# A Mamba and MoE layer on eight cores: z moved into the loop, near inputs on VectorE, other banks, another order ahead of the loop

## The edit

- Ahead of the loop: three warm-up products instead of five; the second half of conv_w is spread later and into post_bank; the deep tiles are normalized by GpSimd and transposed into bu[0]; the own x_dbl product goes into spread[0], half 1 first; the Silus of u follow in another order.
- z0 and z1 are products of the loop (step 1), their Silus follow the deep ones of u (step 7).
- The first group's window inputs are made by VectorE from near rows of B that TensorE spreads into bu[1]; before, GpSimd made them from a DMA's rows.
- The last part of the split of B and C is GpSimd's, and all three first spreads of B stand ahead of the deep convolution of half 1.
- Steps: deep decays 20 to 17, silu 5 to 7, logits 4 to 2, GpSimd's dt 10 to 12, VectorE's dt 9 to 11, the exponents' comparison from behind scan 29 to ahead of scan 30, the flag's product behind the first half of the output product.

```diff
-WARM_UP = 5
+WARM_UP = 3
...
-NEAR_ITEMS = ["raw_near", "raw", "conv0", "z0", "z1", "x_dbl_near", "dt_near", "x_dbl", "dt0", "dt1"]
-PRE_ITEMS = ["conv1", "dt0", "ffn1", "ffn3", "gate1", "gate3"]
-POST_ITEMS = ["conv0", "x_dbl", "dt1", "ffn0", "ffn2", "shared", "gatesT", "gate0", "gate2"]
+NEAR_ITEMS = ["raw_near", "raw", "conv0", "x_dbl_near", "x_dbl", "dt_near", "dt0", "dt1", "B_near"]
+PRE_ITEMS = ["conv1", "z1", "dt0", "ffn1", "ffn3", "gate1", "gate3"]
+POST_ITEMS = ["conv0", "z0", "x_dbl", "dt1", "ffn0", "ffn2", "shared", "gatesT", "gate0", "gate2"]
...
-PE_AT = {'x_dbl': 2, 'dt0': 4, 'dt1': 4, 'ffn0': 7, 'ffn1': 8, 'ffn2': 10, 'ffn3': 10, 'shared': 10, 'gatesT': 15, 'experts': (21, 21, 21, 21), 'flag': 30}
-ACT_AT = {'window1': 5, 'logits': 4, 'silu': 5, 'x_dbl': 10, 'dt': 13, 'window2': 15, 'gelu': 17, 'gates': 18, 'gatesT': 19, 'window3': 20}
+PE_AT = {'z0': 1, 'z1': 1, 'x_dbl': 3, 'dt0': 4, 'dt1': 4, 'ffn0': 7, 'ffn1': 7, 'ffn2': 10, 'ffn3': 10, 'shared': 10, 'gatesT': 14, 'experts': (21, 21, 21, 21)}
+ACT_AT = {'window1': 5, 'logits': 2, 'silu': 7, 'x_dbl': 10, 'dt': 13, 'window2': 15, 'gelu': 17, 'gates': 18, 'gatesT': 19, 'window3': 17}
 PE_FIRST = {'gate0': 16, 'gate1': 16, 'gate2': 17, 'gate3': 17}
-DVE_AT = {'route': 5, 'dt': 9, 'asked': 29, 'gate': (18, 18, 20, 21)}
-POOL_AT = {'window1': 2, 'window2': 5, 'gating': 12, 'dt': 10, 'window3': (11, 13, 14, 16, 17), 'last_c': 24}
+DVE_AT = {'route': 5, 'dt': 11, 'asked': 30, 'gate': (18, 18, 20, 21)}
+POOL_AT = {'window1': 2, 'window2': 5, 'gating': 12, 'dt': 12, 'window3': (13, 14, 15, 16, 17), 'last_c': (22, 24)}
 DEEP_ROWS_AT = 4
...
-        W_INPUTS = [DC * (g + 1) for g in range(NEAR_GROUPS)] + [DC * NEAR_GROUPS + DEEP_STATES]
+        W_INPUTS = [0] + [DC * g for g in range(1, NEAR_GROUPS)] + [DC * (NEAR_GROUPS - 1) + DEEP_STATES]
...
-            spread_B_near(slice(0, len(GROUPS[0])), "B_near_in0")
...
+            pool.wait_ge(S["rstd_done"], 3)
+            for n in DEEP_TILES:
+                pool.tensor_scalar(normed(n), x_tok[:, n, :], mv[:, n, 0:1], rstd[:, n:n + 1],
+                                   ALU.subtract, ALU.mult).then_inc(S["deep_normed"], 1)
...
+            def gate_last_c(h):
+
+                n = NS - 1
+                pool.wait_ge(C_in[n % C_SLOTS // PAIR], 16 * (n // C_SLOTS + 1))
+                pool.wait_ge(S["pre_drained"], pre("z1"))
+                pool.wait_ge(S["post_drained"], post("z0"))
+                pool.tensor_tensor(soft[:, h, :], zs[:, h, :], C_all[:, n % C_SLOTS, :], ALU.mult).then_inc(S["last_c_gate"], 1)
...
-                first = 2 * (k - POOL_AT["gating"])
-                for part in range(first, first + 2):
+                first = 3 * (k - POOL_AT["gating"])
+                for part in range(first, first + 3):
...
+            pool.wait_ge(S["BC_mid"], 1)
+            pool.wait_ge(S["diag_done"], DC)
+            pool.tensor_tensor(split_BC[LOW:P, :], rest_BC[LOW:P, :], split_BC[LOW:P, :], ALU.subtract).then_inc(S["BC_split"], 1)
+            pool.wait_ge(S["BC_split"], 1)
...
-            pool.wait_ge(S["w_dtu_done"], 1)
-            pool.wait_ge(S["B_near_in0"], 16)
-            window_inputs(0)
...
+                if k == POOL_AT["last_c"][0]:
+                    pool.wait_ge(S["w_scanned"], DC + len(GROUPS) - 1)
+                    gate_last_c(0)
...
-            act.wait_ge(S["conv_w_spread"], 2)
-            act.activation(conv_w_all[:, KCONV * P:], pre_bank[:, :], ACT.Copy).then_inc(S["conv_w_copied"], 1)
...
-            act.wait_ge(S["near_filled"], near("conv0"))
-            act.activation(u[:, 0, OWN], bu[0][:, :], ACT.Silu, bias=conv_b[:, 0:1]).then_inc(S["u_done"], 1)
             act.wait_ge(S["pool_tapped"], 2 * KCONV - 1)
             act.activation(u[:, 0, NEAR], convolved[:, 0:NW], ACT.Silu, bias=conv_b[:, 0:1]).then_inc(S["u_near_done"], 1)
             act.wait_ge(S["tapped"], 2 * KCONV)
             act.activation(u[:, 1, OWN], convolved[:, DC * NW:], ACT.Silu, bias=conv_b[:, 1:2]).then_inc(S["u_done"], 1)
-            for h in range(DC):
-                act.wait_ge(S["near_filled"], near("z%d" % h))
-                act.activation(zs[:, h, :], (post_bank, pre_bank)[h][:, :], ACT.Silu).then_inc(S["zs_done"], 1)
+            act.wait_ge(S["near_filled"], near("conv0"))
+            act.activation(u[:, 0, OWN], bu[0][:, :], ACT.Silu, bias=conv_b[:, 0:1]).then_inc(S["u_done"], 1)
             act.preload_act_table_set("natural_log_exp_and_others")
...
-            softplus_log(soft_near[:, :, :], 1)
             act.wait_ge(S["near_filled"], near("x_dbl"))
             act.wait_ge(S["split_zeroed"], 1)
-            act.activation(split_BC[MID:P, :], bu[0][MID:P, :], ACT.Copy).then_inc(S["BC_high"], 1)
+            act.activation(split_BC[MID:P, :], spread[0][MID:P, :], ACT.Copy).then_inc(S["BC_high"], 1)
             act.wait_ge(S["x_dbl_done"], 2)
             act.activation(split_BC[0:2 * NS, :], x_dbl[0:2 * NS, OWN], ACT.Copy).then_inc(S["BC_high"], 1)
-            act.wait_ge(S["xT_done"], 4)
-            act.activation(xnT[:, 0:4 * P], spread[0][:, :], ACT.Copy).then_inc(S["deep_xnT_done"], 1)
+            softplus_log(soft_near[:, :, :], 1)
+            act.wait_ge(S["BC_rest"], 1)
+            act.activation(split_BC[MID:P, :], rest_BC[MID:P, :], ACT.Copy).then_inc(S["BC_mid"], 1)
+            for h in range(DC):
+                softplus_log(soft[:, h, :], 2 + h)
...
+                for h in range(DC):
+                    bank, filled, drained, n = place("z%d" % h)
+                    act.wait_ge(filled, n)
+                    act.activation(zs[:, h, :], bank[:, :], ACT.Silu).then_inc(drained, 1)
...
+                act.wait_ge(S["late_in"], 16 * N_LATE)
+                act.activation(expert_bf[GP:GK, :], expert_rows, ACT.Copy).then_inc(S["expert_done"], 1)
...
             window_decays(0, 0)
-            act.wait_ge(S["BC_rest"], 1)
-            act.activation(split_BC[MID:P, :], rest_BC[MID:P, :], ACT.Copy).then_inc(S["BC_mid"], 1)
-            for h in range(DC):
-                softplus_log(soft[:, h, :], 2 + h)
+            act.wait_ge(S["xT_done"], 4)
+            act.activation(xnT[:, 0:4 * P], bu[0][:, :], ACT.Copy).then_inc(S["deep_xnT_done"], 1)
+            act.wait_ge(S["conv_w_spread"], 2)
+            act.activation(conv_w_all[:, KCONV * P:], post_bank[:, :], ACT.Copy).then_inc(S["conv_w_copied"], 1)
+            window_decays(0, 1)
             act.wait_ge(S["dt_done"], 2)
             decay(0)
-            window_decays(0, 1)
             act.wait_ge(S["dt_done"], 3)
             decay(1)
...
-            norm(range(6, TILES), 2)
...
+            norm(range(6, TILES), 2)
             dve.wait_ge(S["xT_done"], 2)
             dve.tensor_copy(xnT[:, 6 * P:8 * P], y[1][:, 0:2 * P]).then_inc(S["xnT_done_dve"], 1)
             conv_weights()
             convolve(0, 1, RAW_NEAR, NW, NW)
-            convolve(1, 1, DC * RAW_NEAR, DC * NW, T)
             dve.wait_ge(S["x_deep_in"], 16)
             norm_stats(DEEP_TILES, len(NEAR_TILES))
+            convolve(1, 1, DC * RAW_NEAR, DC * NW, T)
 
             dve.wait_ge(S["near_filled"], near("x_dbl_near"))
             dve.tensor_scalar(x_dbl[:, NEAR], spread[1][0:NX, 0:NW], core[0:NX, VALID + 2:VALID + 3], one_row, ALU.mult, ALU.add).then_inc(S["x_dbl_done"], 1)
-            dve.wait_ge(S["late_in"], 16 * N_LATE)
-            dve.tensor_copy(expert_bf[GP:GK, :], expert_rows).then_inc(S["expert_done"], 1)
-            norm(DEEP_TILES, 3)
...
             near_v = y[0][:, 0:DC * NW].rearrange("p (h w) -> p h w", h=DC)
             own_v = (pre_bank, y[1])
+            dve.wait_ge(S["near_filled"], near("x_dbl"))
+            dve.tensor_scalar(x_dbl[:, OWN], spread[0][0:NX, :], 1.0, one_row, ALU.mult, ALU.add).then_inc(S["x_dbl_done"], 1)
             dve.wait_ge(S["near_filled"], near("dt_near"))
             absolute(soft_near[:, :, :], near_v)
-            dve.wait_ge(S["near_filled"], near("x_dbl"))
-            dve.tensor_scalar(x_dbl[:, OWN], bu[0][0:NX, :], 1.0, one_row, ALU.mult, ALU.add).then_inc(S["x_dbl_done"], 1)
             dve.wait_ge(S["BC_high"], 1)
-            dve.tensor_tensor(rest_BC[MID:P, :], bu[0][MID:P, :], split_BC[MID:P, :], ALU.subtract).then_inc(S["BC_rest"], 1)
+            dve.tensor_tensor(rest_BC[MID:P, :], spread[0][MID:P, :], split_BC[MID:P, :], ALU.subtract).then_inc(S["BC_rest"], 1)
+            dve.wait_ge(S["near_filled"], near("dt0"))
+            absolute(soft[:, 0, :], own_v[0][:, :])
             softplus(dt[:, :, NEAR], near_v, soft_near[:, :, :], 1)
-            for h in range(DC):
-                dve.wait_ge(S["near_filled"], near("dt%d" % h))
-                absolute(soft[:, h, :], own_v[h][:, :])
-                if h == 0:
-                    dve.wait_ge(S["BC_mid"], 1)
-                    dve.tensor_tensor(split_BC[LOW:P, :], rest_BC[LOW:P, :], split_BC[LOW:P, :], ALU.subtract).then_inc(S["BC_split"], 1)
```

(150 more changed lines are left out.)

## The computation

```python
x = L0_attn_x                                   # (2, 2048, 128)
xn = _layernorm(x, axis=-1)
x = x + mamba(xn) + ffn(xn)
...
# mamba: D_INNER 256, D_STATE 16, D_CONV 4, DT_RANK 8
u, z = split(xn @ W_in.T); u = silu(causal_conv(u) + conv_b)
dt_r, B, C = split(u @ W_x.T); dt = softplus(dt_r @ W_dt.T + b_dt); A = -exp(A_log)
h = exp(dt * A) * h + (dt * u) * B              # over 2048 steps, for each of 256 channels and 16 states
y = (sum over states of h * C + u * D) * silu(z); out = y @ W_out.T
# ffn: 8 experts of 64, sigmoid scores, top 2, gelu, and one shared expert
```

## Baseline

| | before |
|---|---|
| time, median of 3 runs | 116.96 us (116.88 to 117.28) |
| profiled execution: time, span of the slowest core | 116.93 us, 115.1 us |
| spans of the cores | 111.8 to 115.1 us |
| VectorE busy | 96.8 us (84%) |
| TensorE busy | 89.7 us (78%) |
| ScalarE busy | 72.5 us (63%) |
| GpSimd busy | 72.0 us (63%) |

### Profiler output for the unedited kernel

One profiled execution on the slowest core, in us unless ns is written; L12 is line 12 of the kernel. 1 busy time (PEld: TensorE's weight loads), 2 busy tenths in 40 slices (PEclk: granted clock), 3 DMA queues, 4 the chain that ended last, 5 costly groups with the idle time before them and its releaser, 6 DMA issues.

```text
span 115.1 us, 1151 instructions; the slowest of 8 cores (111.8 to 115.1 us)
## 1 busy us (share of the span) xinstructions
PE 89.7 (78%) x261; PEld 40.2 (35%) x261; DVE 96.8 (84%) x151; ACT 72.5 (63%) x177; POOL 72.0 (63%) x102
## 2 busy tenths in 40 slices
PE   3999999998898599970599974649889459587770
PEld 2435444433443124320343412113159322121760
DVE  0373594867999999999999999995999999999960
ACT  0303409899999969899623823999970799960000
POOL 4340796545229989735997999997800369993400
PEclk9998599999999999999689999965699967999999
DMA  2894000047997100699988301500000000000012
GB/s 75 213 241 127 13 0 0 3 67 88 144 243 196 53 0 3 115 79 172 173 208 166 67 0 42 132 9 0 0 0 6 0 0 3 3 0 0 0 32 73
DMA packets 6071, 7.90 MB, mean 69 GB/s; under 512 B 2092, under 2 KB 3587, under 8 KB 6060
## 3 DMA queue, kind: packets, MB, share of 16 engines
q1 hardware_dynamic: 5752, 7.39, 33.1%
q10 hardware_dynamic: 308, 0.39, 1.1%
HBM read 7.47 MB, written 0.31 MB: 68 GB/s over the span
## 4 chain that ended last, share of the span: by engine, by line
DVE 34%; issue 24%; PE 19%; ACT 11%; POOL 9%; DVEq 0%; POOLq 0%
DVE bu L988 8%; DVE ring L1013 7%; DVE w_decay L1003 7%; PE bu L1117 5%; ACT w_decay L742 5%; POOL hc L677 4%; PE bu L1075 3%; ACT ring L758 2%; POOL w_input L595 2%; DVE asked L900 2%; DVE dt L1043 2%; PE bu L1134 2%; POOL route_sb L621 1%; DVE dt L955 1%; DVE x_tok L863 1%
## 5 line engine op out<-in xcount | busy, mean ns | idle before, releaser
L677 POOL TENSOR_TENSOR hc<-ring,C_all 128x512 f32<-128x512 f32 x30 | 37.6, 1268 | 16.5 <-DVE ring L1013 16.3
L1013 DVE TENSOR_TENSOR_SCAN ring<-ring,w_decay,bu 128x512 f32<-128x512 f32 x32 | 39.6, 1262 | 1.6 <-ACT ring L758 1.5
L1198 PE MATMUL y<-hc,early_s 128*128 128x512 f32 x60 | 35.3, 691 | 5.8 <-POOL hc L677 5.5
L758 ACT ACTIVATE ring<-dt,early_s 128x512 f32<-128x512 f32 x32 | 20.7, 710 | 0.1
L988 DVE TENSOR_TENSOR bu<-dtu,spread 128x512 f32<-128x512 f32 x32 | 20.3, 679 | 0.0
L1198 PEld LDWEIGHTS y<-hc,early_s 128*128 128x128 f32 x60 | 12.2, 218 | 20.2 <-POOL hc L677 14.0
L1090 PE MATMUL spread<-split_BC,pick 128*128 128x512 bf16 x16 | 6.7, 428 | 11.6 <-DVE bu L988 11.1
L751 ACT ACTIVATE w_input<-dt,early_s 128x76 f32<-128x76 f32 (+7 forms) x32 | 12.8, 400 | 4.2 <-DVE w_decay L1003 4.2
L742 ACT ACTIVATE w_decay<-dt,early_s 128x56 f32<-128x56 f32 (+7 forms) x32 | 10.3, 401 | 0.0
L1003 DVE TENSOR_TENSOR_SCAN w_decay<-w_decay,w_input 128x616 f32<-128x616 f32 (+2 forms) x3 | 9.8, 3251 | 0.0
L1090 PEld LDWEIGHTS spread<-split_BC,pick 128*128 128x128 bf16 x16 | 1.5, 100 | 20.8 <-DVE bu L988 18.7
(11 more groups left out here) (185 smaller groups left out, 150.5 us busy)
## 6 DMA issues: line engine op xcount, KB each, us to landing
C_all<-BC_rows SPq DMA_DIRECT2D x8, 512.0 KB, 11.3
late_s<-late SPq DMA_DIRECT2D x1, 704.0 KB
B_near<-BC_rows SPq DMA_DIRECT2D x1, 392.0 KB, 10.2
B_deep<-BC_rows SPq DMA_DIRECT2D x1, 300.0 KB, 3.8
x_tok<-x SPq DMA_DIRECT2D x1, 256.0 KB, 3.2
out<-x_tok SPq DMA_DIRECT2D x2, 128.0 KB, 2.5
B_near<-BC_rows SPq DMA_DIRECT2D x1, 224.0 KB, 7.2
early_s<-early ACTq DMA_DIRECT2D x1, 192.0 KB, 3.3
```

Source lines behind the costliest of these rows:

```text
L677: pool.tensor_tensor(hc[:, k % HC_SLOTS, :], ring[:, k % RING, :], C_all[:, n % C_SLOTS, :], ALU.mult).then_inc(S["hc_done"], 1)
L758: act.activation(ring[:, k % RING, :], dt[:, h, OWN], ACT.Exp, scale=A[:, h * NS + s:h * NS + s + 1]).then_inc(S["dA_done"], 1)
L1013: dve.tensor_tensor_scan(ring[:, k % RING, :], ring[:, k % RING, :], bu[h][:, :], enters, ALU.mult, ALU.add).then_inc(S["h_done"], 1)
L1198: pe.matmul(y[k % DC][:, :], ident, hc[:, k % HC_SLOTS, :], start=False, stop=False, skip_group_check=True).then_inc(S["hc_used"], 1)
```

## Forecast, written ahead of the run

VectorE was taken to set the pace from its first ring scan at 33.05 us almost to the end. 116.96 - 3.6 (head) - 1.5 (loop wait) = 111.9 us, raised to 112.4 for a later clock; range 110.3 to 115.0.

## Timing with the edit

Run time went up by 1.5%.

The changed kernel takes 118.56 us (median of 4 runs, 118.03 to 119.21) against 116.92 us before (4 runs): a ratio of 1.015, 95% interval 1.009 to 1.021. It is slower; 112.4 us was predicted. Some executions find the cores of one die at a lower TensorE clock and take longer: the ratios leave those out, the medians do not. The profiled execution took 118.38 us, its slowest core (core 7) a span of 116.6 us.

A forecast was written before the change was run, and what follows sets the result against it.

The forecast's parts named there:

- The head: Ahead of the loop: an earlier own x_dbl copy and shorter work behind it bring the first ring scan 3.6 us earlier.
- The own x_dbl copy: Ahead of the loop: without the conv_w spread and z before it, this copy comes near 19.4 us, 3.0 us earlier.
- the part behind it: From the own x_dbl copy to the first ring scan: VectorE loses the last split and deep norms, 0.6 us more gained.
- The z work in the loop lies ahead of need: In the loop: the z work lies on TensorE and ScalarE, ahead of need; no time was put down for it.
- The clock may rise later: After three warm-up products instead of five: TensorE's clock may rise later, costing perhaps 1 us, less some that is hidden.
- Deep decays at step 17 use ScalarE's idle time before the gates: In the loop: deep decays at step 17 fill ScalarE's idle time, so VectorE's wait of 1.46 us goes.
- the sum: Whole kernel: 116.96 us less 3.6 for the head and 1.5 for the loop gives 111.9 us, before the clock's cost.

The follow-up runs named there:

- the filler products: The changed kernel plus four TensorE products, whose results nobody reads, in queue gaps ahead of the loop; 115.73 us, ratio 0.984 to the kernel before.

## Looking back

### Why the prediction was wrong

**The main cause.** On the slowest core the change starts the loop 4.5 us earlier and then gives back 8.4 us in it, because decays 7 and 17, which VectorE's scans need, stand in ScalarE's queue behind work that ends late: decay 7 behind four Silus whose products TensorE delivers late, decay 17 behind ten deep decays and five gelus. On that core VectorE waits 4.20 us ahead of the scan of step 7 and 3.93 us ahead of that of step 17, and all eight cores show both waits (2.9 to 4.2 and 3.2 to 4.3 us). With the cause of each taken away (products that nobody reads keep TensorE busy ahead of the loop; the deep decays go back to step 20) the kernel, otherwise as changed, takes 0.974 of the time before instead of 1.015.

**What the waits do not explain.** In all four runs of the changed kernel the slowest core had a mean granted TensorE clock of 0.77 to 0.785, and none had so low a clock in the run with both causes taken away. Among cores above 0.83 the median span went from 114.0 to 110.8 us, so the gain of that run stands without the low ones. But the same count gives the kernel before 113.95 us in its profiled run: at the higher clock the change about breaks even, and the loss of 1.5% in the slowest core comes from the waits and the lower clock together. Their shares were not isolated.

**The head: right in mechanism, larger on the slowest core.** The prediction put the first ring scan at 29.5 us, 3.6 us earlier, by taking the second conv_w spread and z out of the way and the last split off VectorE. It came at 28.57 us, 4.48 us earlier; over the cores it came 1.7 to 4.6 us earlier, 3.4 us on average. The own x_dbl copy alone came 3.93 us earlier instead of 3.0, and the part behind it gave 0.55 us instead of 0.6.

**"The z work in the loop lies ahead of need": the first step that failed.** The prediction put this work at nothing. What counts is its place in two queues that are worked in order. ScalarE cannot make decay 7 before the four Silus of step 7 (two of the deep u, two of z); these wait 6.87 us, for the deep convolution of half 1 and for the products of z, which TensorE does behind it. So the term of 0 measured 4.20 us of waiting on VectorE. Two things meet in it, and each was taken away alone. With z back ahead of the loop the wait was gone on every core, though TensorE's granted clock was 0.50 from 25 to 30 us there as well. With the filler products and z left in the loop the deep convolution of half 0 took 3.44 us instead of 5.41 and the wait was 0 on five cores and 0.8 us on three, instead of 2.9 to 4.2. So it is z in the loop together with a TensorE at half clock; either alone leaves at most 0.8 us. The change also put the deep convolution of half 0 behind the logits and a diagonal product in TensorE's queue (it starts at 28.52 us instead of 25.09); what that adds was not tried.

**"The clock may rise later" after a shorter warm-up: the right worry in the wrong place.** The prediction took about 0.5 us more for it. No such cost shows: the granted clock was 0.50 for about 3 us in both kernels, from 8.7 to 11.6 us in the changed one and from 11 to 14 us before, the two raw products of the own tokens took 1.94 us in both, and the own convolution 3.97 us instead of 4.15. What made the warm-up products 1.7 times as long per column stays open: the granted clock reads 1.00 there, from 3 to 8 us, in both. The clock fell again later, from 22 us on. Ahead of that, TensorE was busy 4.13 us of 5 from 15 to 20 us and 1.86 of 2 from 20 to 22, and then 1.07 of 3; before it was 5.00, 2.00 and 2.60, and the clock stayed at 1.00. Here it went to 0.50 (1.2 GHz), and stayed there until after 32 us, through the logits, the diagonal and most of the deep convolution. The Trainium skill ("TensorE: Matmul & The Clock Gate", Part 1) says that the low clock is the default and that activity releases it; the trace agrees, with the clock back at 1.00 from 33 us, after TensorE had been busy without a gap from 25 us. The products of z were not what kept the clock up before: put back, they left it at 0.50 from 25 to 30 us. Nor do the filler products keep it up everywhere: on three cores it was about 0.54 from 22 to 25 us with TensorE busy 4.8 to 5.0 us of the 5 from 20 to 25; these three had been busy 4.1 to 4.5 us of the 5 before that, the other five 4.8 to 5.0. Which part of the change lets the clock fall is not settled.

**"Deep decays at step 17 use ScalarE's idle time before the gates": the second step that failed.** The idle time was there (3.90 us ahead of the gates before), but it lies behind decay 17, and step 17 begins with the deep decays, then come five gelus and two table loads, then decay 17. So 4.30 us of decays, with 0.63 us for the expert rows, went ahead of the gelus instead of into the hole: the first gelu started at 64.56 us instead of 55.88. These two make 4.9 us of the 8.7; ScalarE was already 3.7 us later when it came to them. TensorE, which needs the first gelu's bank for its next product, stood still 4.49 us and resumed at half clock. The prediction's term of -1.46 us became one of about +2.5: the old wait of 1.46 us at step 20 did go, for one of 3.93 us at step 17. With the deep decays back at step 20 and nothing else altered that wait was gone on all cores, and the kernel took 0.987 of the time before.

**What the sum left out on the good side.** Three VectorE instructions got 2.84 us shorter in all. Added to the 1.5 us lost, that would make some 4 us; this is an estimate and an upper one, as part of such time ahead of a wait is hidden in it.

**What stays open.** Waits that were taken away came back in part at the first gate: with z ahead of the loop, deep decays at step 20 gave no further gain (0.990 after 0.992), and its slowest cores still waited 5.1 us in three pieces. The rows name ScalarE's decays and TensorE's product for the first gate as what ended them; nothing was run to isolate this. Deep decays at step 18, behind decay 17 and ahead of the gates, where the idle time is, were not tried.

### What to carry to other kernels

When work moves from the head into a loop, ask which item stands behind it in the same engine's queue and when that item is needed; the moved work's length says little, the wait that it brings with it says much. An idle stretch of an engine is usable only from the place in its program where it occurs: one step earlier can mean ahead of a block that feeds two other engines. And when work leaves TensorE, look at its busy share and granted clock in the stretches that follow: here the clock fell to half behind a thinner stretch, and four products that nobody reads cost less than that. And look at the clock of every core before a difference of one or two per cent is called an effect of the change.

### What the hardware showed

- The length of a small VectorE instruction with operands in SBUF depends on what GpSimd does. The comparison of exponents, 128x32, took 1.86 us on core 7 and 0.63 us on core 0 of the kernel before, each time while GpSimd ran its 1.3 us products, and 0.18 us on both in the changed kernel, where GpSimd had none running. No run isolates why.
- From 40 to 60 us cores 2, 3, 6 and 7 of the changed kernel were granted 0.76 to 0.81, cores 0, 1, 4 and 5 0.96 to 1.00, by the windows of each. That is between the two levels. The Trainium skill ("TensorE: Matmul & The Clock Gate", Part 1, on the peak-current limiter) gives 13/16 for a whole die once three of its cores run dense matmuls; the number agrees with the 0.81, but here it held two cores of each die and not the other two.
- Four products that nobody reads, put into TensorE's queue ahead of the loop, shortened the changed kernel: the ratio to the time before went from 1.015 to 0.984, and the median span of the cores with a mean clock above 0.83 from 114.0 to 111.4 us.
